# Down product of a quantised feed-forward block in float16 parts, with its intermediate kept in PSUM

## The diff under test

The down product takes its operands as float16: the high and the low part of the intermediate, the high and low part of the weights, and a third copy of the high weights times 2^-10, for the low part of the intermediate, which is kept 2^10 times larger. The weights of the down product are scaled by a power of two from their largest scale, as the other two already were, so a third row of scales is loaded at the start and the factors that undo it are made by four small VectorE instructions. `inter` writes its result back into the PSUM bank of the up product instead of the tile T; both halves are taken from there, so the next up product waits for `lo_done` in place of `inter_done`, as the second transpose at the end of a pass does. The tiles T, ih and il no longer share memory, which moves the wait on the down product from Gelu to the two halves. The order of some ScalarE and VectorE work changes: the first exponential of a unit goes ahead of `inter_high(N + 1)`, the high part of the second pair of exponentials goes behind the next unit's first Gelu, `inter(N + 1)` goes ahead of `negative_max`, and `cx` has two buffers. At the start the loads of the first tokens move from the SP queue to the ACT queue, and those of the scales the other way.

```diff
-        WD = sb("WD", [P, NT, 2, D], F32R)
+        WD = sb("WD", [P, NT, 3, D], F16)
...
-        ih = sb("ih", [P, 2, TILE], F32R)
-        ring = (cursor[0] + 31) // 32 * 32
-        T, cursor[0] = place("T", [P, 2, TILE], F32, ring)
-        il, _ = place("il", [P, 2, TILE], F32R, ring)
+        ih = sb("ih", [P, 2, TILE], F16)
+        T = sb("T", [P, 2, TILE], F32)
+        il = sb("il", [P, 2, TILE], F16)
+        Tx = sb("Tx", [P, 2, TILE], F32)
+        ihx = sb("ihx", [P, 2, TILE], F16)
+        ilx = sb("ilx", [P, 2, TILE], F16)
...
                 if r == 0:
-                    for h in range(2):
-                        sp.dma_start(X[:, 2 * h:2 * h + 2, :], xv[:, 2 * h:2 * h + 2, :]).then_inc(x_first[h], 16)
+                    for w in range(3):
+                        sp.dma_start(sca[:, w, :], (gate_sc, up_sc, down_sc)[w][0::HD, :].rearrange("b (c j) -> b c j", j=P)).then_inc(sca_in, 16)
...
+                if ROUNDS[r][0] == DOWNS:
+                    act.wait_ge(w_hi, 2 * r + 2)
+                    n, m = ROUNDS[r][1:]
+                    act.activation(WD[:, n:n + m, 2, :], WD[:, n:n + m, 0, :], ACT.Copy, scale=1.0 / LOW).then_inc(w_small, m)
 
             def gelu(N):
                 act.wait_ge(g_ready, N + 1)
+                if N >= NT:
+                    act.wait_ge(inter_done, N - 1)
+                elif N >= 4:
+                    act.wait_ge(inter_done, N - 3)
+                act.activation(ring((T, Tx), N), ps[:, gate_bank(N), :], ACT.Gelu_apprx_tanh, scale=w_down[:, 0:1]).then_inc(gelu_done, 1)
+
+            def inter_high(N):
+                act.wait_ge(inter_done, N + 1)
                 if N >= NT:
                     act.wait_ge(d_done, N - 1)
                 elif N >= 4:
                     act.wait_ge(d_done, N - 3)
-                act.activation(ring((T, Tx), N), ps[:, gate_bank(N), :], ACT.Gelu_apprx_tanh, scale=w_down[:, 0:1]).then_inc(gelu_done, 1)
-
-            def inter_high(N):
-                act.wait_ge(inter_done, N + 1)
-                act.activation(ring((ih, ihx), N), ring((T, Tx), N), ACT.Copy).then_inc(hi_done, 1)
+                act.activation(ring((ih, ihx), N), ps[:, up_bank(N), :], ACT.Copy, scale=1.0 / LOW).then_inc(hi_done, 1)
...
                     gelu(N)
+                    if u == 0 and batch(c - 1):
+                        p_high(c - 1, 7)
+                    if u > 0 and batch(c):
+                        p_high(c, 2 * u - 1)
...
+                    if batch(c):
+                        exps(c, 2 * u)
+                    inter_high(N + 1)
                     if last:
                         y_high(f + 1, 0, GATE)
-                    inter_high(N + 1)
                     if batch(c):
-                        exps(c, 2 * u)
                         p_high(c, 2 * u)
...
                         exps(c, 2 * u + 1)
-                        p_high(c, 2 * u + 1)
...
             def inter(N):
                 dve.wait_ge(u_ready, N + 1)
                 dve.wait_ge(gelu_done, N + 1)
-                t = ring((T, Tx), N)
-                dve.scalar_tensor_tensor(out=t, in0=ps[:, up_bank(N), :], scalar=w_down[:, 1:2], in1=t, op0=ALU.mult,
+                up = ps[:, up_bank(N), :]
+                dve.scalar_tensor_tensor(out=up, in0=up, scalar=w_down[:, 1:2], in1=ring((T, Tx), N), op0=ALU.mult,
                                          op1=ALU.mult).then_inc(inter_done, 1)
 
             def inter_low(N):
                 dve.wait_ge(hi_done, N + 1)
-                dve.tensor_tensor(ring((il, ilx), N), ring((T, Tx), N), ring((ih, ihx), N).bitcast(F32),
-                                  ALU.subtract).then_inc(lo_done, 1)
+                if N >= NT:
+                    dve.wait_ge(d_done, N - 1)
+                elif N >= 4:
+                    dve.wait_ge(d_done, N - 3)
+                dve.scalar_tensor_tensor(out=ring((il, ilx), N), in0=ring((ih, ihx), N), scalar=-LOW, in1=ps[:, up_bank(N), :],
+                                         op0=ALU.mult, op1=ALU.add).then_inc(lo_done, 1)
...
+                    if u == 3 and batch(c + 2):
+                        qk_low(c + 2, 0)
+                    inter(N + 1)
                     if u == 1 and batch(c):
                         negative_max(c, 1)
                     if u == 3 and batch(c + 1):
                         negative_max(c + 1, 0)
-                    if u == 3 and batch(c + 2):
-                        qk_low(c + 2, 0)
-                    inter(N + 1)
...
                 if f == 0 and n >= 2:
-                    pe.wait_ge(inter_done, N - 1)
+                    pe.wait_ge(lo_done, N - 1)
                 if f > 0 and n > 0:
-                    pe.wait_ge(inter_done, N)
+                    pe.wait_ge(lo_done, N)
...
-                    mm = pe.matmul(o, ring((il, ilx), N)[:, tok], WD[:, n, 0, :], start=False, stop=(n == NT - 1),
+                    mm = pe.matmul(o, ring((il, ilx), N)[:, tok], WD[:, n, 2, :], start=False, stop=(n == NT - 1),
                                    skip_group_check=True)
...
                     if odd and u == 3 and f + 1 < 2 * TILES:
-                        pe.wait_ge(inter_done, NT * (f + 1))
+                        pe.wait_ge(lo_done, NT * (f + 1))
                         transpose_y(f + 1, 1, UP)
```

More of the change, by code:

```diff
@@ L37 @@
 W_UP = 2.0 ** 12
+LOW = 2.0 ** 10
 EPS = 1e-5
@@ L107, in macaron_kernel @@
         auxr, _ = place("auxr", [P, S], BF16, e)
-        Tx, e = place("Tx", [P, 2, TILE], F32, cursor[0] - 2 * 2 * 384 * 4 + 2048)
-        ilx, _ = place("ilx", [P, 2, TILE], F32R, e - 2 * TILE * 4)
-        ihx, _ = place("ihx", [P, 2, TILE], F32R, e)
         Ph = sb("Ph", [P, 2, 2, 384], F16)
@@ L113, in macaron_kernel @@
         cs = sb("cs", [P, 8, HD], F32)
-        cx = sb("cx", [P, 2, D], F32)
+        cx = sb("cx", [P, 2, 2, D], F32)
         CT = sb("CT", [P, 2, KT, S], F32R)
@@ L118, in macaron_kernel @@
         onesb = sb("onesb", [P, P], BF16)
[L119 to L124, removed]
+        sca = sb("sca", [P, 3, P], F32)
+        scd = sb("scd", [P, 3, P], BF16)
+        scm = sb("scm", [P, 3], F32)
+        scp = sb("scp", [P, 3], I32)
+        w_up = sb("w_up", [P, 3], F32)
+        w_down = sb("w_down", [P, 3], F32)
         region = (cursor[0] + 31) // 32 * 32
@@ L144, in macaron_kernel @@
         sc_top = sem("sc_top")
+        sc_back = sem("sc_back")
         x_first = [sem(f"x_first{h}") for h in range(2)]
@@ L157, in macaron_kernel @@
         w_lo = sem("w_lo")
+        w_small = sem("w_small")
         wa_hi = sem("wa_hi")
@@ L376, in w_low @@
                     pool.tensor_tensor(weights(r, par, 1), split2(wf[:, r % 2, par, 0:columns(r)], ROUNDS[r][0]),
-                                       hi.bitcast(F32) if ROUNDS[r][0] == DOWNS else hi, ALU.subtract).then_inc(w_lo, 1)
+                                       hi, ALU.subtract).then_inc(w_lo, 1)
             def v_remainder(j):
@@ L504, in context_high @@
                 act.activation(CT[:, 0], ps[:, MISC, :].rearrange("p (k t) -> p k t", k=KT), ACT.Copy).then_inc(ct_hi, 1)
-            for w in range(2):
-                act.dma_start(sca[:, w, :], (gate_sc, up_sc)[w][0::HD, :].rearrange("b (c j) -> b c j", j=P)).then_inc(sca_in, 16)
+            xv = x.rearrange("b (s p) d -> p (b s) d", p=P)
+            for h in range(2):
+                act.dma_start(X[:, 2 * h:2 * h + 2, :], xv[:, 2 * h:2 * h + 2, :]).then_inc(x_first[h], 16)
             act.wait_ge(const_init, 7)
@@ L514, in _ @@
             w_high(2)
+            act.wait_ge(sc_back, 4)
             for c in STEPS:
@@ L601, in scale_bounds @@
             def scale_bounds():
-                dve.wait_ge(sca_in, 32)
+                dve.wait_ge(sca_in, 48)
                 dve.tensor_reduce(scm[:], sca[:], AX.X, ALU.max).then_inc(scm_done, 1)
@@ L606, in scale_bounds @@
                 dve.wait_ge(scm_done, 1)
-                dve.tensor_tensor(scd[:], identb[:].unsqueeze(1).to_broadcast([P, 2, P]),
-                                  scm[:].unsqueeze(2).to_broadcast([P, 2, P]), ALU.mult).then_inc(scd_done, 1)
+                dve.scalar_tensor_tensor(out=scd[:], in0=scm[:].unsqueeze(2).to_broadcast([P, 3, P]), scalar=2.0 ** -100,
+                                         in1=identb[:].unsqueeze(1).to_broadcast([P, 3, P]), op0=ALU.max,
+                                         op1=ALU.mult).then_inc(scd_done, 1)
             def scale_factors():
                 dve.wait_ge(sc_ready, 1)
-                dve.tensor_reduce(scm[:], ps[:, MISC, 0:2 * P].rearrange("p (w j) -> p w j", w=2), AX.X,
+                dve.tensor_reduce(scm[:], ps[:, MISC, 0:3 * P].rearrange("p (w j) -> p w j", w=3), AX.X,
                                   ALU.max).then_inc(sc_top, 1)
@@ L616, in scale_factors, with result_factors @@
                 dve.wait_ge(sc_top, 2)
-                dve.tensor_scalar(scm[:], scp[:].bitcast(F32), 2.0 ** -100, None, ALU.max).then_inc(sc_top, 1)
```

(37 more changed lines are left out.)

## The computation

```python
def ffn(x, gate_W_packed, gate_scales, up_W_packed, up_scales, down_W_packed, down_scales):
    xt = x.reshape(B * S, H)                       # 2048 x 256
    Wg = dequant_nvfp4(gate_W_packed, gate_scales) # 2048 x 256, codes 0 .. 6 with a sign, times a scale
    Wu = dequant_nvfp4(up_W_packed, up_scales)     # 2048 x 256
    Wd = dequant_nvfp4(down_W_packed, down_scales) # 256 x 2048
    gate = jnp.einsum('th,nh->tn', xt, Wg)
    up = jnp.einsum('th,nh->tn', xt, Wu)
    gelu = jnp.tanh(0.7978845608028654 * (gate + 0.044715 * gate ** 3)) * gate * 0.5 + gate * 0.5
    inter = gelu * up
    return jnp.einsum('tn,hn->th', inter, Wd)

x = x + 0.5 * ffn(layernorm(x), ...)
x = x + attention(layernorm(x), Wqkv, b_qkv, Wout, b_out)
x = x + 0.5 * ffn(layernorm(x), ...)
```

## Where the time went without the edit

| | before |
|---|---|
| time, median of 3 | 724.49 us |
| profiled execution: time, span | 724.23 us, 722.4 us |
| mean granted TensorE clock | 0.995 |
| PE busy | 679.8 us (94%) |
| PE weight loads busy | 476.2 us (66%) |
| DVE busy | 477.0 us (66%) |
| ACT busy | 429.2 us (59%) |
| POOL busy | 195.3 us (27%) |
| chain that ended last, by engine | PE 57%, DVE 19%, ACT 12%, issue 9% |
| PE busy in 0 to 72 us | 53.6 us |
| PE busy in 180 to 590 us | 395.1 us |
| PE busy in 590 to 720 us | 126.8 us |

### Profiler output for the unedited kernel

The page is one execution under the profiler, slowest core; times in us unless marked ns, Lnnn a source line. Parts: engine busy times, 40 slices in busy tenths (PEclk is TensorE's granted clock), DMA queues, the critical chain, the costliest instruction groups (busy, mean ns, idle before and its releaser), DMA issues.

```text
span 722.4 us, 13063 instructions
## 1 busy us (share of the span) xinstructions
PE 679.8 (94%) x5037; PEld 476.2 (66%) x5037; DVE 477.0 (66%) x985; ACT 429.2 (59%) x634; POOL 195.3 (27%) x171
## 2 busy tenths in 40 slices
PE   5886899999989999999999999999999999999996
PEld 2454566767666777677677677686666676666664
DVE  6995964478767778667787676887757453354333
ACT  2542533343786877877877877877877863333332
POOL 3544500010343243323424324323341420000000
PEclk9998999999999999999999999999999999999999
DMA  2552000332403302203302304205200000000000
GB/s 94 181 180 68 30 8 1 44 44 37 53 2 46 45 2 46 46 2 45 46 1 46 45 2 64 27 1 78 43 2 1 2 31 1 1 0 30 1 1 30
DMA packets 25184, 25.80 MB, mean 36 GB/s; under 512 B 2595, under 2 KB 23331, under 8 KB 25123
## 3 DMA queue, kind: packets, MB, share of 16 engines
q1 hardware_dynamic: 24850, 24.83, 18.2%
q10 hardware_dynamic: 272, 0.13, 0.1%
HBM read 9.93 MB, written 2.10 MB: 17 GB/s over the span
## 4 chain that ended last, share of the span: by engine, by line
PE 57%; DVE 19%; ACT 12%; issue 9%; DMA 1%; POOL 1%; ACTq 0%; DVEq 0%
PE ps L856 31%; PE ps L907 5%; PE ps L909 5%; PE ps L910 5%; DVE T L669 4%; ACT Pf L491 4%; ACT L448 3%; DVE dT L651 2%; DVE ps L709 2%; PE ps L1005 2%; DVE il L674 2%; PE ps L1051 2%; ACT T L448 2%; PE ps L1028 1%; DVE wf L661 1%
## 5 line engine op out<-in xcount | busy, mean ns | idle before, releaser
L856 PE MATMUL ps<-yT,WU 128*128 128x512 f16 x768 | 188.0, 381 | 4.9 <-POOL WU L376 4.9
L856 PE MATMUL ps<-yT,WG 128*128 128x512 f16 x762 | 187.2, 382 | 0.5 <-DVE yT L598 0.3
L669 DVE SCALAR_TENSOR_TENSOR T<-ps,w_down,T 128x512 f32<-128x512 f32 x120 | 89.7, 748 | 103.9 <-PE ps L856 81.7
L398 POOL TENSOR_TENSOR Pl<-Pf,Ph 128x768 f16<-128x768 f32 x64 | 105.6, 1652 | 189.4 <-ACT Ph L498 189.1
L907 PE MATMUL ps<-WD,ih 128*128 128x256 f32 x480 | 149.9, 312 | 3.7 <-POOL WD L376 2.0
L452 ACT ACTIVATE ih<-T 128x512 fp32r<-128x512 f32 x120 | 75.7, 631 | 124.7 <-DVE T L669 124.7
L448 ACT ACTIVATE T<-ps,w_down 128x512 f32<-128x512 f32 x120 | 82.3, 685 | 89.2 <-PE ps L856 88.0
L909 PE MATMUL ps<-WD,ih 128*128 128x256 f32 x480 | 134.9, 281 | 0.0
L910 PE MATMUL ps<-WD,il 128*128 128x256 f32 x480 | 134.7, 281 | 0.0
L856 PEld LDWEIGHTS ps<-yT,WU 128*128 128x128 f16 x768 | 74.0, 98 | 88.7 <-POOL WU L376 6.1
L674 DVE TENSOR_TENSOR il<-T,ih 128x512 fp32r<-128x512 f32 x120 | 83.2, 693 | 50.2 <-ACT ih L452 49.7
(11 more groups left out here) (129 smaller groups left out, 898.3 us busy)
## 6 DMA issues: line engine op xcount, KB each, us to landing
QS<-HL SPq DMA_DIRECT2D x48, 128.0 KB, 4.4
KS<-HL SPq DMA_DIRECT2D x48, 128.0 KB, 4.3
out<-X SPq DMA_DIRECT2D x8, 256.0 KB, 2.6
X<-in_x SPq DMA_DIRECT2D x1, 1536.0 KB, 7.0
wqs<-in_wqkv SPq DMA_DIRECT2D x1, 768.0 KB, 4.4
X<-in_x SPq DMA_DIRECT2D x2, 256.0 KB, 3.2
pk<-in_gate_pk SPq DMA_DIRECT2D x4, 128.0 KB, 2.7
sc<-in_gate_sc SPq DMA_DIRECT2D x4, 128.0 KB, 2.8
```

Source lines behind the costliest of these rows:

```text
L398: pool.tensor_tensor(Pl[:, p % 2], Pf[:, p % 2], Ph[:, p % 2], ALU.subtract).then_inc(pl_done, 1)
L669: dve.scalar_tensor_tensor(out=t, in0=ps[:, up_bank(N), :], scalar=w_down[:, 1:2], in1=t, op0=ALU.mult, op1=ALU.mult).then_inc(inter_done, 1)
L856: mm = pe.matmul(out, w[:, a, kt, col], b(kt), start=(kt == 0 and j == 0), stop=(kt == KT - 1 and j == 2))
```

## On the chip

Faster: a run takes 4.2% less time than it did.

| | before | after |
|---|---|---|
| time, median | 723.89 us (4 runs, 718.85 to 724.61) | 691.79 us (4 runs, 691.17 to 693.57) |
| ratio after / before, 95% interval | | 0.9575 (0.9527 to 0.9622) |
| profiled execution's span | 722.4 us | 691.5 us |
| PE busy | 679.8 us (94%) | 659.9 us (95%) |
| DVE busy | 477.0 us | 481.8 us |

The account below looks back on a forecast made before the run. The prediction took TensorE to bound the kernel nearly everywhere the change acts. Its sum was 724.5 - 15 (down product) - 5 (order) + 3 (pass ends) + 1 (pass 0 and start) = 708.5, stated as 708 us, range 699 to 716 us.

Parts of the forecast that it names:

- The term for the order: Attention stretch: of 8.9 us put down to the exponential and part of 15.8 us weight-load waits, about 5 us come back.
- The mechanism for it: Attention stretch: TensorE idles before the transposed scores because the exponential runs behind the high half, which waits for VectorE.
- A down product shorter by 0.12 us in each of 128 chunks, 15 us: Down product on TensorE: 1.30 us at the f16 rate instead of 1.42 us, about 15 us less over 128 chunks.
- No wait of the up product for the low half in steady chunks: Steady chunks: the chain through DVE, ACT and DVE ends 0.39 us early, less 0.12 us, so no wait.
- 3 us for seven ends of a pass: Seven pass ends: the transpose now waits for the low half, 0.5 us allowed each, 3 us together.
- The rival, a slower kernel through slower halves in PSUM: PSUM halves stretch the chain 0.5 us; 128 up products wait about 0.23 us each; 733 us; chance of slower 0.04.
- Pass 0 and the start, 1 us more: Pass 0 and start: six more small ScalarE copies, beside GpSimd waits that end later anyway, counted as 1 us.

## Afterwards

### Why the prediction was wrong

The forecast was 708 us, from 699 to 716; measured were 691.8 us, against 723.9 us. The direction was right. The mechanisms were named, but several terms of the sum were mis-sized, the one for the new order by far the most.

**Main cause: the order of ScalarE and VectorE work around the exponentials, with a PSUM home for the product that lets this order pay.** Of 30.9 us in the two profiles 21.3 us were won in passes 2 to 5, the four with the exponentials of the attention (407.4 to 386.1 us). With every order taken back, and the float16 operands and the product in PSUM kept, the kernel took 713.4 us and these passes 406.1 us: on these operands 20.0 us are the order's. A path of runs from there, one or two moves at a time, gives each its size:

| step | time | passes 2 to 5 | worth there |
|---|---|---|---|
| kernel before | 723.9 us | 407.4 us | |
| float16 operands, product in PSUM | 713.4 us | 406.1 us | -1.3 (within the scatter of the kernel before) |
| product with up ahead of the negative maxima | 702.5 us | 396.0 us | -10.1 |
| context sums scaled as soon as they are summed | 700.0 us | 393.5 us | -2.5 |
| float16 high part of the second exponential deferred behind the next Gelu | 687.5 us | 381.0 us | -12.5 |
| first exponential ahead of the high half: the kernel after | 691.8 us | 386.1 us | +5.1 |

The sizes depend on the path. Taken back alone from the finished kernel, the place of the product costs 0.3 us and the deferral 8.5 us. With the order first and the operands second, the new order on the kernel with fp32r operands gives 9.4 us (398.0 us), float16 operands with the product still in SBUF 3.3 us more (394.7 us), and the PSUM home the last 8.6 us.

**The term for the order: it should give back about 5 us.** This step failed. It priced only PE's recorded waits for the exponential (8.9 us and a part of 15.8 us) and stopped there. The whole order was worth 20 us, because these passes are one loop through PE, VectorE and ScalarE: exponential, its high part, table load, Gelu, product, high half of the product, next exponential. PE was 96% busy, yet in the chain of waits VectorE and ScalarE, with the issue between them, held fifteen stretches of 10.9 to 14.8 us; in the kernel after none is over 9.8 us. Before, VectorE waited 21.9 us for Gelu and ScalarE 50.9 us for the product in these passes; after, 4.0 and 17.2 us, while VectorE's wait for the high half rose from 18.8 to 33.1 us. PE's idle time fell by 10.3 us, from 14.9 to 4.6 us. It would have risen to 20.4 us without the new order. PE's busy time fell too, by 11.0 us, where 64 shorter down products explain 7: with the same products it was 385.7 us under the old order, 381.4 us under the new one. So the idle time in front of PE understated what the loop cost.

**The mechanism for it: the exponential runs behind the high half, which waits for VectorE, and moving it ahead helps.** The wait was there: 0.84 us of ScalarE in front of an exponential. But the prediction left it to the exponential's new place, which cost time in both orders tried: with it alone taken back from the finished kernel the time was 687.5 us and the four passes took 381.0 us, 5.1 us less, and in the kernel without the deferral it cost 1.2 us (393.5 to 394.6 us). The product's place shortened that wait in its stead: 10.1 us with the exponential behind the high half, but 0.3 us with it ahead. So the two probably cure the same wait, and with the product at its old place the earlier exponential may still help; the run that would show it was not made. The two moves that helped most, the product's place and the deferral, are not in the prediction.

**A down product shorter by 0.12 us in each of 128 chunks, 15 us.** The price of a chunk was right: 1.31 us against 1.42 us. With the product in SBUF and float16 operands, passes 1, 6 and 7 fell by 2.0 us each, 16 times 0.126 us. But the sum multiplied it by all chunks as if PE set the pace everywhere. In the four attention passes with the old order PE was busy 6.8 us less and idle 5.5 us more, and 1.3 us came out.

**No wait of the up product for the low half in steady chunks, and 3 us for seven ends of a pass.** The first half held: the chain through the low half ended 0.29 us ahead of the next up product, where 0.27 us were forecast. The ends cost more: 3.8 us in front of the seven transposes, and 2.8 us in front of the second up product at the start of passes 1, 6 and 7, which was overlooked: no down product stands there between the first two up products of a pass. With the product in SBUF passes 1, 6 and 7 were 1.3 us shorter each. In the attention passes with the old order the up products waited 5.1 us for the low half as well.

**The rival, a slower kernel through slower halves in PSUM.** It did not come: the product took 0.76 us and the low half 0.69 us from PSUM, as before (0.75 and 0.69 us). Its price was added up wrongly besides: the forecast's own 708.5 us and 29 us of waits make 738 us, not 733. The PSUM home is a gain with this order: with the product in SBUF the kernel took 699.5 us, and the four passes 394.7 us, 8.6 us more. There the 64 low halves took 63.7 us of VectorE instead of 43.9 us, as they met GpSimd's subtraction of the probabilities.

**Pass 0 and the start, 1 us more.** Pass 0 became 6.9 us shorter, which is the second largest part of the miss, and no run shows its cause. All eight kernels with float16 operands, the finished one among them, ended it between 92.9 and 96.3 us, the three with fp32r operands between 100.1 and 101.7 us, so it goes with the operand side and not with the order. In the trace before one pair of low parts of the down weights took GpSimd 4.8 us at 57 us, while VectorE decoded from SBUF to SBUF, and PE waited 4.7 us for it; after, the same pair took 1.3 us. Which of the operands, the loads at the start or the tiles of their own moved that meeting was not tried and stays open.

### What to carry to other kernels

Where PE is 96% busy but the chain of waits runs through other engines for microseconds at a time, price the loop and not PE's recorded waits. Here a shorter matmul gave little until the loop was cut, and four small operations on 16 columns in front of the one that another engine waited for held it back by 0.7 us in the case shown. Moves in such a loop are not additive, so take them back one by one from both ends; one of those made here cost 5.1 us unseen under the gain of the others. When a reorder moves a VectorE operation beside a GpSimd one, look at its duration and not only its place, and count whether both of its inputs lie in SBUF.

### What the runs showed of the hardware

With the product in SBUF, the low half is a VectorE operation on 128x512 with both inputs in SBUF. Each of the 28 that started while GpSimd subtracted two SBUF tiles in passes 2 to 5 ended 0.54 to 0.56 us after GpSimd did: 1.17 us against 0.69 us in the pair shown, up to 2.15 us, and 20 us more over all 64. In the three cases where it started 0.15 to 0.19 us ahead of the subtraction, GpSimd's took 2.00 to 2.03 us instead of 1.65 us. With one input in PSUM, 31 low halves overlapped a subtraction and none took over 0.69 us.

The Trainium skill, page "SBUF — State Buffer", section "SBUF: two separate sides", says that the port pair which VectorE and GpSimd share is locked for a whole instruction, and that a VectorE instruction with two SBUF inputs contends for it against a GpSimd one that reads SBUF. These traces agree, with the 1.17 us beside the 0.69 us above, and with an end that follows GpSimd's by the same 0.55 us whatever the overlap was.
